# A routed and shared FFN: subject weights gathered as ready blocks, slot codes in two steps, shared groups spread 2-3-3

## The diff under test

The host lays out a table of 4 x 8 x 32 rows of 129 numbers: for each place j in a tile, each subject and each row, the weights at columns 32 j to 32 j + 31 of a row of zeros, and the bias last. For each tile one indirect DMA gathers 128 of these rows, which are the block-diagonal weight and its bias; three groups of buffers are kept. The selection, its matmuls and the block building go. The slot code is split into expert and position by rounding in float, in two instructions in place of five. The shared FFN is woven into passes 1 and 2 (`EARLY = 2`), into three turns of the expert loop, and three groups are left for the tail. Before the expert loop the indices stand ahead of the first weight remainders.

```diff
-EARLY = 3
+EARLY = 2
+WROW = P + 1
+WRING = 3
...
+HALF_CAP = CAP / 2 - 0.5
+TO_CAP = 1.5 * 2 ** 23 * CAP
...
         @block.gpsimd
+            def gather_weights(g):
+                if g == 0:
+                    pool.wait_ge(s["sel_row_done"], 1)
+                wait(pool, s["yrow_done"], (g - WRING + 1) * GT)
+                for q in range(GT):
+                    pool.indirect_dma_start(wblk[:, g % WRING, q, :], None, table,
+                                            bass.IndirectOffsetOnAxis(sel_row[:, g * GT + q:g * GT + q + 1], 0),
+                                            bounds_check=SPT * NSUB * C - 1, oob_is_err=False).then_inc(wblk_in[g % WRING], 16)
+
+            gather_weights(0)
+            gather_weights(1)
...
+            gather_weights(2)
...
             for b in range(NB):
-                shared = b > 0
-                if shared:
+                shared, ahead = 0 < b <= EARLY, b * 2 + WRING
+                if b > 0:
                     carry_of(b * 2 - 1)
+                if shared:
                     left_of_h(b - 1, 0)
                     left_of_h(b - 1, 1)
+                if ahead - 1 < NG and b > 0:
+                    gather_weights(ahead - 1)
+                if b > 0:
                     scores_of(b - 1)
+                if shared:
                     left_of_h(b - 1, 2)
-                left_of_y(b, slot_of(b))
+                if b < EARLY:
+                    left_of_y(b, slot_of(b))
+                if ahead < NG:
+                    gather_weights(ahead)
                 if shared:
                     left_of_h(b - 1, 3)
                     left_of_h(b - 1, 4)
                     left_of_h(b - 1, 5)
                 carry_of(b * 2)
+            left_of_y(EARLY, slot_of(EARLY))
...
         @block.vector
-            def build_blocks(g, par):
-                dve.wait_ge(s["selw_done"], g + 1)
...
-            def select(b):
...
             def codes_of(r):
...
-                nc.vector.tensor_scalar(slot_i[:, :, :], s8[:, :, :], -1.0, None, ALU.add).then_inc(s["sloti_done"], 1)
-                dve.wait_ge(s["sloti_done"], r + 1)
-                nc.vector.tensor_scalar(pos_i[:, :, :], slot_i[:, :, :], CAP - 1, None, ALU.bitwise_and)
-                nc.vector.tensor_scalar(exp_i[:, :, :], slot_i[:, :, :], 7, None, ALU.arith_shift_right).then_inc(s["split_done"], 1)
-                dve.wait_ge(s["split_done"], r + 1)
-                nc.vector.tensor_copy(pos_h[:, :, :], pos_i[:, :, :])
-                nc.vector.tensor_copy(exp_h[:, :, :], exp_i[:, :, :]).then_inc(s["code_done"], 1)
+                nc.vector.tensor_scalar(exp_h[:, :, :], s8[:, :, :], TO_CAP, -TO_CAP, ALU.add, ALU.add).then_inc(s["exp_code_done"], 1)
+                dve.wait_ge(s["exp_code_done"], r + 1)
+                nc.vector.scalar_tensor_tensor(pos_h[:, :, :], s8[:, :, :], HALF_CAP, exp_h[:, :, :],
+                                               ALU.add, ALU.subtract).then_inc(s["code_done"], 1)
...
-            for e in range(2):
-                for k in range(KD):
-                    left_of_w(e, e, k)
             indices()
             for e in range(XS):
                 read_index(e, e, 0)
             write_index(0, 0)
+            for e in range(2):
+                for k in range(KD):
+                    left_of_w(e, e, k)
...
+            if len(TAIL) > 1:
+                left_of_tail(1)
+            to_sum = iter(SUMS)
+            gated(TAIL[0], 0)
+            for i, g in enumerate(TAIL):
+                for u in range(1, UNITS):
+                    gated(g, u)
+                    left_of_h(g, u - 1)
+                    if i > 0 and u == 1:
+                        add_half(TAIL[i - 1], 1)
+                    if i > 0 and u in (2, 4):
+                        combine(next(to_sum))
+                if i + 2 < len(TAIL):
+                    left_of_tail(i + 2)
+                left_of_h(g, UNITS - 1)
+                combine(next(to_sum))
+                if i + 1 < len(TAIL):
+                    gated(TAIL[i + 1], 0)
+                    add_half(g, 0)
             add_shared(NG - 1)
-            for g in SUMS[4:]:
+            for g in to_sum:
                 combine(g)
...
         @block.tensor
-            def select_weights(g, par):
...
             def rows(g, par, rounds):
-                pe.wait_ge(s["wblk_done"], g + 1)
+                pe.wait_ge(wblk_in[g % WRING], (g // WRING + 1) * GT * 16)
...
+            unit(TAIL[0], 0, 0)
+            for i, g in enumerate(TAIL):
+                for u in range(1, UNITS):
+                    unit(g, u, i % 2)
+                if i + 1 < len(TAIL):
+                    unit(TAIL[i + 1], 0, (i + 1) % 2)
+                down(g, None)
```

More of the change, by code:

```diff
@@ L58, in slot_of @@
 def slot_of(b):
-    return (b + 1) % 2 if isinstance(b, int) else b * -1 + 3
+    return (b + EARLY) % 2
 def build_adaln_moe(nc, x, subj, table, gate_t, w13_t, w2_t, sw13_t, sw2_t, out):
@@ L89, in build_adaln_moe @@
         gate_sb = sb("gate_sb", [P, KD, E], F32)
[L91 to L98, removed]
+        subj_sb = sb("subj_sb", [P, NT], I32)
+        subj_row = sb("subj_row", [P, NT], F32)
+        block_row = sb("block_row", [P, 1], F32)
+        row_base = sb("row_base", [P, 1], F32)
+        sel_row = sb("sel_row", [P, NT], I32)
+        wblk = sb("wblk", [P, WRING, GT, WROW], F32)
         y_all = sb("y_all", [P, NT, KD, P], F32)
-        front = sb("front", [P, max(2 * GT * D + 2 * GTOK, SLOTS * D + 4 * P + 4 * INTER, 4 * GT * D)], F32)
+        front = sb("front", [P, max(2 * GT * D, SLOTS * D + 4 * P + 4 * INTER, 4 * GT * D)], F32)
         yrow = front[:, 0:2 * GT * D].rearrange("p (a q n) -> p a q n", a=2, q=GT)
-        subj_sb = front[:, 2 * GT * D + 2 * GTOK:2 * GT * D + 2 * GTOK + B].bitcast(I32)
-        sel = front[:, 2 * GT * D:2 * GT * D + 2 * GTOK].bitcast(BF16).rearrange("p (a h n) -> p a h n", a=2, h=2)
         def carve(start, *shape):
@@ L184, in build_adaln_moe @@
         ones = sb("ones", [P, P], BF16)
-        zeros_h = sb("zeros_h", [P, P], F16)
         zeros = sb("zeros", [P, D], F32)
+        zeros_h = zeros[:, 0:P // 2].bitcast(F16)
         iota_p = sb("iota_p", [P, 1], F32)
@@ L193, in build_adaln_moe @@
         iota_c = sb("iota_c", [P, P, TOPK], F16)
-        iota_e = iota_c[:, 0:E, :]
+        iota_e = sb("iota_e", [P, E, TOPK], F16)
         bank = [ctx.enter_context(nc.psum_tensor(f"bank{i}", [P, 512], F32)) for i in range(8)]
         unit_ps = [bank[i][:, :].rearrange("p (w t) -> p w t", w=2) for i in range(2)]
-        selw_ps = [bank[2 + a][:, 0:GT * CW].rearrange("p (q w) -> p q w", q=GT) for a in range(2)]
         yT_ps = [bank[2 + h][:, :].rearrange("p (q k c) -> p q k c", q=2, k=KD) for h in range(2)]
@@ L218, in build_adaln_moe @@
         for name in (
[L219 to L220 removed]
+            "pool_const", "dve_passed", "pool_passed", "iota_done", "slot0_done", "block_row_done", "ids_done", "consts", "one_hot_const", "subj_in",
+            "gate_in", "sw_in", "row_base_done", "subj_row_done", "sel_row_done",
             "swhi_done", "swlo_done",
@@ L233, in build_adaln_moe @@
         x_in = [sem(f"x_in{i}") for i in range(2)]
+        wblk_in = [sem(f"wblk_in{i}") for i in range(WRING)]
         y_stored = [sem(f"y_stored{i}") for i in range(2)]
@@ L243, in over_bodies @@
         def over_bodies(eng, body):
-            body(0)
-            body(1)
-            with eng.Fori(2, NB) as b:
+            for b in range(NB):
                 body(b)
@@ L256, in build_adaln_moe @@
         LATE = list(range(EARLY, NG))
+        TAIL = list(range(EARLY + LOOPED, NG))
         SUMS = [0, 2, 1, *range(3, NG)]
@@ L270, in _ @@
         def _(sp):
-            sp.dma_start(subj_sb[:, :], subj.to_broadcast([P, B])).then_inc(s["subj_in"], 16)
-            sp.dma_start(table_sb[:, :, :], table.rearrange("(h p) w -> p h w", p=P)).then_inc(s["table_in"], 16)
+            for j in range(SPT):
+                sp.dma_start(subj_sb[j * C:(j + 1) * C, :], subj[j:j + 1, :].to_broadcast([C, NT])).then_inc(s["subj_in"], 16)
             def load_group(g):
@@ L322, in _ @@
                 load_w2(slot, slot)
-            start_sum(EARLY - 1)
+            for g in range(2, EARLY):
+                start_sum(g)
             for slot in range(2):
@@ L364, in _ @@
         def _(pool):
+            nc.gpsimd.iota(iota_p[:, :], [[1, 1]], base=0, channel_multiplier=1,
+                           allow_small_or_imprecise_dtypes=True).then_inc(s["iota_done"], 1)
             nc.gpsimd.memset(ident[:, :], 1.0)
@@ L560, in body @@
             def body(b):
-                shared = not (isinstance(b, int) and b == 0)
-                behind = not (isinstance(b, int) and b <= 1)
+                shared, behind = 0 < b <= EARLY, b > 1
                 if shared:
@@ L567, in body @@
                 take_rows(b * 2, 0, b)
-                if not shared:
-                    round_shared_weights()
                 if shared:
```

(156 more changed lines are left out.)

35 lines of the change are left out of this document (8 added, 27 removed).

## The program it belongs to

```python
w = weights[subjects]; b = bias[subjects]              # (8, 32, 32), (8, 32)
y = einsum('bct,bcd->bdt', x, w) + b[:, :, None]       # x: (128, 32, 256)
xf = y.reshape(-1, 256)                                # N = 4096 rows
scores = softmax(xf @ gate_w.T)                        # 64 experts
gate_vals, idx = top_k(scores, 6)
pos = running count of the row within its expert; keep = pos < 128
h = silu(xe @ w1.T) * (xe @ w3.T)                      # 176 wide, per expert
routed = sum over 6 of (h @ w2.T)[expert, pos] * gate_val * keep
z = silu(xf @ sw1.T) * (xf @ sw3.T) @ sw2.T            # shared, 352 wide
out = x + routed + z
```

## Where the time went without the edit

| | before |
|---|---|
| median of 3 runs | 410.01 us (408.29 to 414.08) |
| profiled execution, its own time | 408.79 us |
| profiled execution, its span | 407.0 us |
| busy: PE, DVE, ACT, POOL | 334.0, 299.5, 200.8, 220.0 us |
| first `rows` matmul | 9.74 us |
| 88 to 100 us: PE, DVE busy | 12.00, 11.55 us |
| 110 to 120 us: PE, DVE busy, granted clock | 4.70, 9.74 us, 0.80 |
| 120 to 135 us: PE, DVE busy, granted clock | 6.65, 11.44 us, 0.50 |
| last matmul ends, last sum ends | 388.7 us, 403.7 us |

### Profiler output for the unedited kernel

How to read it: one execution, slowest core, us unless ns; L and a number is a source line. 1 busy time by engine, 2 the same in 40 slices (tenths; PEclk the granted TensorE clock), 3 DMA queues, 4 the chain that set the end, 5 groups by cost and what they waited for, 6 DMA issues and landing times. The chain is left out here.

```text
span 407.0 us, 9164 instructions
## 1 busy us (share of the span) xinstructions
PE 334.0 (82%) x2451; PEld 299.7 (74%) x2451; DVE 299.5 (74%) x907; ACT 200.8 (49%) x472; POOL 220.0 (54%) x203
## 2 busy tenths in 40 slices
PE   2879999999925387899998999899999998799810
PEld 1669899899824276787787888788887876689810
DVE  5395999999998366676767786776777686654864
ACT  1735557456542254565554575645565555442300
POOL 5225325335320377887788887888777777460000
PEclk9969999999965579999999999999999999999975
DMA  7856616705308459999998999999999989559997
GB/s 215 274 178 191 204 49 208 234 2 180 105 0 250 145 143 277 242 259 246 228 240 208 266 260 254 237 220 235 260 234 240 242 221 257 124 56 302 315 380 252
DMA packets 62973, 85.77 MB, mean 211 GB/s; under 512 B 9217, under 2 KB 46945, under 8 KB 62945
## 3 DMA queue, kind: packets, MB, share of 16 engines
q1 hardware_dynamic: 50656, 66.53, 52.2%
q0 software_dynamic: 12288, 18.88, 24.1%
HBM read 58.92 MB, written 26.48 MB: 210 GB/s over the span
## 5 line engine op out<-in xcount | busy, mean ns | idle before, releaser
L465 POOL DMA_INDIRECT acc_dram<-front,wi x64 | 104.4, 1632 | 32.8 <-issue 9.5
L456 POOL DMA_INDIRECT back<-rows_dram,ri x64 | 70.4, 1099 | 35.8 <-DVE ri L889 16.6
L883 DVE TENSOR_TENSOR ylo<-w,yhi 128x352 fp32r<-128x352 f32 x128 | 66.5, 521 | 6.9 <-ACT yhi L600 6.3
L1218 PE MATMUL bank<-w,front 88*128 88x256 f32 x256 | 65.8, 379 | 0.6 <-DVE front L945 0.6
L1109 PE MATMUL bank<-yhi,sw13hi 128*128 128x256 f32 (+1 forms) x192 | 56.7, 295 | 1.0 <-DVE hf L799 1.0
L1109 PE MATMUL bank<-yhi,sw13lo 128*128 128x256 f32 (+1 forms) x192 | 54.6, 284 | 0.0
L1109 PE MATMUL bank<-ylo,sw13hi 128*128 128x256 f32 (+1 forms) x192 | 54.3, 283 | 0.0
L1200 PE MATMUL bank<-yhi 128*128 128x352 f32 x128 | 50.9, 397 | 2.2 <-DVE ylo L883 2.1
L600 ACT CAST yhi<-w 128x704 fp32r<-128x704 f32 x64 | 50.6, 792 | 0.0
L1218 PEld LDWEIGHTS bank<-w,front 88*128 88x128 f32 x256 | 45.5, 189 | 4.3 <-issue 0.8
L623 ACT COPY front<-bank 128x256 f32<-128x256 f32 x64 | 23.8, 372 | 42.6 <-PE bank L1218 29.3
(11 more groups left out here) (125 smaller groups left out, 776.3 us busy)
## 6 DMA issues: line engine op xcount, KB each, us to landing
w<-w_t SPq DMA_DIRECT2D x64, 352.0 KB, 4.4
w<-w_t SPq DMA_DIRECT2D x64, 176.0 KB
acc_dram<-zeros SPq DMA_DIRECT2D x13, 512.0 KB, 6.2
x_all<-x SPq DMA_DIRECT2D x8, 512.0 KB, 5.7
rows_dram<-front SPq DMA_DIRECT2D x8, 512.0 KB, 3.2
out<-x_all SPq DMA_DIRECT2D x8, 512.0 KB, 5.8
back<-acc_dram SPq DMA_DIRECT2D x6, 512.0 KB, 7.4
y_all<-acc_dram SPq DMA_DIRECT2D x6, 512.0 KB, 7.9
```

Source lines behind the costliest of these rows:

```text
L456: pool.indirect_dma_start(xe[:, slot, :], None, rows_dram, bass.IndirectOffsetOnAxis(ri[:, slot, 0:1], 0), bounds_check=N - 1, oob_is_err= ...
L465: pool.indirect_dma_start(acc_dram[a], bass.IndirectOffsetOnAxis(wi[:, slot, 0:1], 0), ey[:, slot, :], None, bounds_check=N + CAP - 1, oob ...
L883: nc.vector.tensor_tensor(w13lo[slot % 2][:, k, :], w13[:, slot, k, :], w13hi[slot % 2].bitcast(F32)[:, k, :], ALU.subtract).then_inc(s["w ...
L1218: last = mm(ey_ps, ehT[0:IH, slot % 2, k, :], w2[:, slot, k, :], start=(k == 0), stop=(k == 1))
```

## Measured

Slower: a run takes 1.3% more time than it did.

The changed kernel takes 415.07 us (median of 20 runs, 411.87 to 419.0), the kernel before 409.44 us in the same comparison (median of 20, 407.35 to 414.08). The ratio is 1.013, 95% interval 1.010 to 1.016: slower by about 5.6 us, clear of noise but within 2%, where 11 us less had been forecast.

A forecast was written before the change was run, and what follows sets the result against it. TensorE was taken to bound the routing, with VectorE setting the pace behind it. Routing gains of about 14 us less a tail cost of 3.4 us gave net -11, from 410 to 399 us, range 390 to 410.

The forecast's parts named there:

- +3.4 us for the tail: Tail after the experts: the moved group's 12.9 us on TensorE less 9.5 us saved behind it costs 3.4 us.
- the moved group: Third shared FFN group, 108 matmuls, moved from the last routing pass to the tail: about 12.9 us of TensorE there.
- 18.3 us less about 9 us: Behind TensorE's end: 18.3 us of combines, late load and store shrink to about 9 us; 9.5 us saved.
- pass 0 may begin a microsecond or two later: Routing start: a group needs four gathers, 1.10 us each on GpSimd, after the indices, delaying pass 0 1-2 us.
- the way to slower: Passes 1 and 2: 16 gathers delay remainders TensorE needs; if all shows, 17.6 us more, 416 us; chance of slower 0.09.
- Routing gains about 14 us: Whole routing: gains in passes 1 and 2, the last pass, drain codes and index order total about 14 us.
- The third shared group in the last pass: Last routing pass: without this group it falls from TensorE's bound to VectorE's, gaining perhaps 6 us.
- The codes: Slot codes on VectorE: three of five small steps go, about 1.1 us for each of eight groups.
- the drain behind the last pass: After the last routing pass: the shorter slot codes give 2 us.
- Placing the indices before the weight remainders: Between routing and experts: indices placed ahead of the weight remainders give 2 us.

## Looking back

### Why the prediction was wrong

**The main cause: the gathers cost the routing more than the work that they replaced.** The blocks come by 32 indirect DMAs, each 1.06 us of GpSimd, and with gaps one every 1.3 us. With blocks already picked in DRAM brought by one plain load for each group from SyncE, and all else as in the changed kernel, the kernel took 397.0 us (4 runs) instead of 415.07 us, and the first expert gather, where the routing ends, came at 116.61 us instead of 133.52 us. With the old selection put back instead, it took 407.85 us, 0.998 of the kernel before (0.995 to 1.002). Against ready blocks the selection thus costs 10.9 us and the gathers cost 18.1 us. With such blocks the change would have been 3% faster (interval 2% to 4%); with the gathers it was 1.3% slower. Codes, order of the indices and spread, with the selection kept, together gained nothing that is clear of noise.

**The sum against the traces.** The forecast had -14 us for the routing and +3.4 us for the tail. The two profiled executions show -5.0 us for the routing and +6.6 us for the tail, and two terms that the forecast did not have: +1.7 us from the first expert gather to the first expert's product, and +3.9 us from the first expert to the last. The sum had slips of its own too. It named one or two microseconds for a later pass 0 and then did not subtract them: its gains add up to 14 us without them. By its own row of 128 matmuls in 15.00 us the moved group of 108 is 12.7 us, not 12.9 us, and 18.3 us less about 9 us is 9.3 us, not 9.5 us.

**The step that failed: "pass 0 may begin a microsecond or two later".** The first rows began at 15.35 us instead of 9.74 us, the first shared unit 7.2 us later than before. The four gathers, counted at 1.10 us each, run one every 1.3 us (5.34 to 10.53 us). Their landing, which the sum had left out, took 4.8 us more; in a run with the other loads held back it took 1.55 us, so most of it was traffic. And GpSimd's own order moved: constants and remainders came behind the gathers and beside VectorE's softmax, where one instruction went from 0.29 us to 3.07 us. The gathers of the first three groups together cost 12.2 us of routing: the first expert gather came at 128.84 us with only them, and at 116.61 us with plain loads. The Trainium skill ("DMA: Bandwidth & Descriptors", Anatomy of one DMA) gives about 2.0 us plus bytes / 436,000 for a transfer issued from GpSimd; for the 66 KB of one tile that is an estimate of 2.15 us. By that, counted from the end of the fourth gather's instruction, the first rows would have begun near 12.7 us. The trace comes near it only in the quiet case (1.55 us from the end of the instruction, 2.55 us from its start), and not under load (4.8 us and 5.8 us).

**The gathers inside the passes stood in the sum at nothing, and were named as the way to slower, at 17.6 us.** That price brought the kernel to 416 us, next to the measured time, but for another reason. With the gathers of groups 3 to 7 left out the kernel took 408.8 us, 6.3 us less than the changed one. What they did in pass 1 was to push GpSimd's tensor work beside VectorE's one-hot comparison. Four of those took 4.96 us with the gathers and 1.95 us without them, `hf` came late, and TensorE stood for 3.07 us. Its granted clock was then 0.50 and 0.66 in the next two stretches of 2 us, and stayed at 1.00 there without those gathers. The Trainium skill ("SBUF — State Buffer", Who interferes with whom) says that a VectorE instruction with two SBUF inputs contends with a GpSimd instruction that reads SBUF. The trace agrees with it: the comparison has two SBUF inputs, and GpSimd read SBUF at that time, for the scores and for two kinds of remainders. The rest of the gathers' cost, 11.8 us of the 18.1 us, is the start.

**"Routing gains about 14 us" undervalued the work removed, and was wrong in sum.** Without gathers the first expert gather came 21.9 us earlier than before, with them 5.0 us. The third shared group in the last pass was worth more than its 6 us: with the gathers in place, moving it out shortened the routing by 11.9 us. The codes were over-valued: at 1.1 us a group they should have been worth 8.8 us of VectorE, and measured beside the old selection the five steps of 1.24 us became two of 0.67 us, 4.6 us in all. The first step had been read off one row of 0.73 us; its mean over the eight groups was 0.54 us, and 0.18 us in the drain behind the last pass. There the codes gave not 2 us but 0.7 us, 0.37 us for each of two groups. Placing the indices before the weight remainders, also put at 2 us, gained nothing. From the end of the last one-hot step to the first index copy it took 5.54 us in both kernels: VectorE now stood idle 4.78 us for the table's last matmul, in which the 1.82 us of remainders would have fitted. Behind it the order cost 1.7 us, since from the first expert gather to the first expert's product it took 9.51 us instead of 7.79 us, and more than 9.3 us in every run with the new order.

**The tail was put at 3.4 us and cost 6.6 us.** The saving behind TensorE was as forecast: the late load of 8.00 us left the chain, and from the last matmul to the end of the last sum it took 3.3 us instead of 15.0 us. The mis-sized term was the moved group: 12.9 us forecast, 18.3 us measured (TensorE's tail went from 28.2 us to 46.5 us). The combines that now lie between the units are not free. For groups 2 and later a combine is two additions, 2.45 us of VectorE, and a shared unit lasts 1.4 us; each of two such combines made TensorE wait 1.25 us, and the wait ahead of the last down step grew from 1.54 us to 2.61 us. After that last gap the granted clock from 401.6 to 407.8 us was 0.72, and 36 matmuls took 6.03 us instead of 4.48 us. This last part is not certain to come: with the selection put back the same gap of 2.61 us was followed by a clock of 1.00, the 36 matmuls took 4.37 us, and the tail cost 5.0 us instead of 6.6 us. With one of the two additions left out the gaps of 1.25 us went, TensorE's tail fell from 46.5 to 41.5 us, and the kernel took 408.19 us, 0.998 of before.

**The spread itself was right.** With the third group put back into the last routing pass, gathers and codes kept, the kernel took 419.94 us: the 2-3-3 spread gains 4.9 us in this kernel (11.9 us in the routing, less 6.4 us in the tail).

**Open.** In the profiled runs the 64 experts took 212.05 us before and 215.99 us after, with the same loop. In the four profiles with gathers in the passes it lay between 212.89 and 215.99 us, in the four without them between 211.54 and 213.05 us. One profile of each kernel does not settle whether the gathers lengthen this stage too, and no run shows how they would; these 3.9 us are left unexplained. It was not tried either whether another place in GpSimd's order, or one gather group fewer ahead, takes the gathers' cost away.

### What to carry to other kernels

An indirect DMA is priced by three things, not one: its time on GpSimd, its landing under the traffic of that moment, and the work that stands behind it in GpSimd's order. Where it feeds the first instruction of the kernel, all three are on the path. Work removed from a full engine is worth its time only if what replaces it isn't placed on an engine whose order feeds the full one. And work that "fits inside" another engine's time must be shorter than that engine's buffering: two additions of 1.2 us between units of 1.4 us did not fit, one did.

### What the runs showed of the hardware

- VectorE instructions stretch beside GpSimd's tensor work: a 128x256 `tensor_scalar` from 0.29 us to 3.07 us beside an iota of 2.52 us and a remainder of 2.51 us; a 128x768 comparison of 16-bit numbers from 0.5 us to 1.24 us each.
- The landing of a 66 KB gather depends on what else is queued: 1.55 us with one load beside it, 4.8 us with the loads of the start.
- A wait of TensorE can cost again through the clock, whose two levels are 1.00 (2.4 GHz) and 0.50 (1.2 GHz). In the run with half the combine left out, TensorE waited 3.55 us in pass 1, and the granted clock was 0.50 from 54 to 62 us; in the run without gathers in the passes there was no such wait, and it stayed at 1.00. Windows of the two, that order:

```profile
58.00:64.00 6.00, 6.00 (x32) 6.00 (x32) 3.36 (x18) 5.69 (x9) 2.17 (x5) 0.56 0.11 40
```

```profile
58.00:64.00 6.00, 6.00 (x52) 5.75 (x51) 2.85 (x15) 2.60 (x5) 1.06 (x3) 1.00 0.03 9
```

Both stretches are full of matmuls, 32 in one and 52 in the other. In the profiled run of the changed kernel the wait was 3.07 us, and the clock was 0.50 from 54 to 56 us, 0.66 from 56 to 58 us and 1.00 again from 58 us; its pass 2 began 3 us earlier (64.86 against 67.86 us). The tail shows the same spread: behind a gap of 2.61 us the last 36 matmuls took 6.03 us at a clock of 0.72 in the changed kernel, 4.37 us at 1.00 with the selection put back, and 4.50 us with plain loads. The middle half of the changed kernel's times spans 3.6 us (413.2 to 416.8 us) and that of the kernel before 1.3 us (408.8 to 410.1 us). Part of this may come from the clock, which was not tested.
